# The transformer's preparation moved into the first mixture of experts

## The edit

`prepare` is deleted. Its loads, masks and norm products go into `shared_moe`, as do the statistics of the first 12 tiles of `x` and the normalization of the first 4; the other 12 are normalized in the transformer's first step. The context and the conditioning vector come already transposed from the host (`ctx_t`, `cond_t`), as the other weight layouts do. The buffers they fill belong to a new class `Start`, made ahead of both stages. The four constants of the expert choice are set by GpSimd instead of VectorE, and the transformer's constant rows are set behind its first norm.

```diff
-def shared_moe(nc, x_sb, ident, ins):
+def shared_moe(nc, x_sb, ident, start, ins):
...
+        def preload(sp):
+            sp.dma_start(before[:, :], ins["m1_before"]).then_inc(loaded_before, 16)
+            sp.dma_start(emb_t[:, :], ins["cond_t"]).then_inc(loaded_n, 16)
+            sp.dma_start(n_b[:, :], ins["n_b"]).then_inc(loaded_n, 16)
+            sp.dma_start(m8[:, :], ins["mask"]).then_inc(loaded_n, 16)
+            sp.dma_start(cm8[:, :], ins["cmask"]).then_inc(loaded_n, 16)
+            sp.dma_start(n_w[:, :, :], ins["n_w"]).then_inc(loaded_n, 16)
+            sp.dma_start(w_in[:, SHARED, :, :], ins["m0_in"][SHARED]).then_inc(loaded_shared, 16)
+            sp.dma_start(w_out[:, SHARED, :, :], ins["m0_out"][SHARED]).then_inc(loaded_shared, 16)
+
+        route(nc, x_sb, ident, ins["m0_router"], xn, x_t, probs, "route0", preload)
...
+        ADA_PARTS = ((0, 8), (8, N_ADA))
...
+                sp.dma_start(start.ctx_t[:, :, :], ins["ctx_t"]).then_inc(loaded_r, 16)
+                sp.dma_start(start.rope[:, :, :], ins["rope"]).then_inc(loaded_r, 16)
...
+                nc.gpsimd.memset(zeros[:, :], 0.0).then_inc(constant_set, 1)
+                nc.gpsimd.memset(ones[:, :], 1.0).then_inc(constant_set, 1)
...
                 for t in range(TILES):
                     nc.gpsimd.indirect_dma_start(
                         out=y[:, t, :], out_offset=None, in_=sorted_y[:, :],
-                        in_offset=bass.IndirectOffsetOnAxis(ap=read_row_u[:, t:t + 1], axis=0)).then_inc(gathered, 16)
+                        in_offset=bass.IndirectOffsetOnAxis(ap=read_row_u[:, t:t + 1], axis=0))\
+                        .then_inc(gathered_b[t // QT], 16)
...
+                def ada_products(part):
+                    for a in range(*ADA_PARTS[part]):
+                        last = mm(ada_out[:, a * BATCH:(a + 1) * BATCH], n_w[:, a // 2, a % 2 * D:(a % 2 + 1) * D],
+                                  emb_t[:, :], start=True, stop=True)
+                    last.then_inc(ada_ready, 1)
...
-                pe.wait_ge(loaded, 32 * EXPERTS + 16)
+                pe.wait_ge(loaded_n, 80)
+                ada_products(0)
+                pe.wait_ge(loaded, 32 * NULL)
                 turn_x(0, 0)
                 slots_in_step(step, 2, 2 + FULL)(pe)
                 dense(REST, up, down)
+                ada_products(1)
...
-                dense(REST, hidden, add)
+                for b in REST:
+                    hidden(b)
+                dve.wait_ge(o_free, len(FIRST) + SLOTS + 2)
+                add_expert(0)
+                measure(0)
+                add(REST[0])
+                add_expert(1)
+                measure(1)
+                add(REST[1])
                 dve.wait_ge(o_free, BATCH + SLOTS + 2)
-                dve.wait_ge(gathered, 16 * TILES)
-                for t in range(TILES):
-                    last = v.scalar_tensor_tensor(out=x_sb[:, t, :], in0=y[:, t, :], scalar=weight[:, t:t + 1],
-                                                  in1=x_sb[:, t, :], op0=ALU.mult, op1=ALU.add)
-                last.then_inc(choice, 1)
-                dve.wait_ge(choice, PLACED + 1)
+                add_expert(2)
+                measure(2)
+                dve.wait_ge(rstd_steps, 2)
+                dve.wait_ge(measured, 3)
+                for t in range(QT):
+                    v.tensor_scalar(start.h[:, t, :], x_sb[:, t, :], start.mv[:, t, 0:1], start.rstd[:, t:t + 1],
+                                    ALU.subtract, ALU.mult)
+                add_expert(3)
+                ada = start.ada[:, :, :, :, :].rearrange("p l n g b -> p (l n g) b")
+                gains = start.ada[:, :, :, 0, :].rearrange("p l n b -> p (l n) b")
+                dve.wait_ge(ada_ready, 2)
...
+                if t == "A" and first_step(st):
+                    for rows in ROWS_FIRST:
+                        set_ones(nc.vector, rows).then_inc(rows_set, 1)
...
-            for t in ROWS_FIRST:
-                set_ones(nc.vector, t).then_inc(rows_set, 1)
...
             def step(st):
                 work(st)
-                if st.l is None and st.s0 == -2:
+                if first_step(st):
+                    for t in range(TILES - QT, TILES):
+                        last = nc.vector.bn_stats(start.stats[:, t, :], x_sb[:, t, :])
...
+                    dve.wait_ge(rstd_x_steps, 2)
+                    for t in range(QT, TILES):
+                        last = nc.vector.tensor_scalar(h[:, t, :], x_sb[:, t, :], start.mv[:, t, 0:1],
+                                                       start.rstd[:, t:t + 1], ALU.subtract, ALU.mult)
+                    last.then_inc(x_steps, 1)
+                    dve.wait_ge(x_steps, 3)
                     for t in ROWS_LATER:
                         set_ones(nc.vector, t).then_inc(rows_set, 1)
```

More of the change, by code:

```diff
@@ L729, in loop_steps, with transformer @@
         run(Step(s))
-def transformer(nc, x_sb, ident, passed, ins):
+def transformer(nc, x_sb, ident, start, passed, ins):
     with ExitStack() as ctx:
@@ L735, in transformer @@
         sb, ps, sem = mem.sb, mem.ps, mem.sem
[L737 to L743, removed]
+        h, ctx_t, ada, rope, mask_d, cmask_d = (start.h, start.ctx_t, start.ada, start.rope, start.mask_d,
+                                                start.cmask_d)
         q_hat = [sb(f"q_hat{i}", [P, HEADS, SEQ], BF16) for i in range(2)]
@@ L809, in transformer @@
         w_a_loaded, w_c_loaded, w_e_loaded = sem("w_a_loaded"), sem("w_c_loaded"), sem("w_e_loaded")
+        rstd_x_steps, x_steps = sem("rstd_x_steps"), sem("x_steps")
         n_reads = {"q": 1, "k": PARTS + 1, "cq": 1, "ck": PARTS + 1}
@@ L847, in set_ones, with first_step @@
             return eng.memset(t[64:P, :, :].rearrange("p h t -> p (h t)").bitcast(I32), 0x3F803F80)
+        def first_step(st):
+            return st.l is None and st.s0 == -2
         def c0(st, thread):
@@ L856, in _, with set_up, rstd_rest @@
         def _(pool):
-            set_ones(nc.gpsimd, k_hat[0]).then_inc(setup_done, 1)
+            nc.gpsimd.memset(minus_half[:, :], -0.5).then_inc(setup_done, 1)
             pool.wait_ge(setup_done, 1)
[L859 to L863, removed]
+            def set_up():
+                set_ones(nc.gpsimd, k_hat[0]).then_inc(setup_done, 1)
+                pool.wait_ge(setup_done, 2)
+                nc.gpsimd.memset(v_aug[:, :, :, :, :], 1.0).then_inc(setup_done, 1)
+                nc.gpsimd.memset(cv0[:, :, :], 1.0).then_inc(setup_done, 1)
+                nc.gpsimd.memset(cv1[:, :, :], 1.0).then_inc(setup_done, 1)
+                pool.wait_ge(setup_done, CONSTANTS)
+            def rstd_rest():
+                pool.wait_ge(x_steps, 2)
+                rest = slice(QT, TILES)
+                nc.gpsimd.tensor_scalar(start.rstd[:, rest], start.mv[:, rest, 1], LN_EPS, None, ALU.add)\
+                    .then_inc(rstd_x_steps, 1)
+                pool.wait_ge(rstd_x_steps, 1)
+                nc.gpsimd.tensor_tensor(start.rstd[:, rest], start.rstd[:, rest], start.minus_half[:, rest], ALU.pow)\
+                    .then_inc(rstd_x_steps, 1)
             def rstd_of(st, piece):
@@ L873, in rstd_of @@
                     .then_inc(rstd_done[t], 1)
+                if t == "A" and first_step(st):
+                    pool.wait_ge(rstd_done["A"], 1)
+                    set_up()
             def cut(n):
@@ L893, in run @@
                     nc.gpsimd.tensor_tensor(p[:, 2, :], rest[:, 0:w], p[:, 1, :], ALU.subtract).then_inc(step, 1)
+                    if n == "k" and first_step(st):
+                        rstd_rest()
                 return run
@@ L1063, in values @@
             def values(st, piece, l_ps):
+                if first_step(st):
+                    pe.wait_ge(setup_done, CONSTANTS)
                 wait_l_read(pe, st, ("A", "lnT", 0))
@@ L1190, in pv @@
                 last.then_inc(pv_done, 1)
-            pe.wait_ge(setup_done, CONSTANTS)
             pe.wait_ge(o_cleared, 1)
@@ L1261, in gelu @@
                 return run
-            act.wait_ge(setup_done, CONSTANTS)
             loop_steps(act, run_plan({
@@ L1384, in step @@
                 work(st)
-                if st.l is None and st.s0 == -2:
+                if first_step(st):
+                    for t in range(TILES - QT, TILES):
+                        last = nc.vector.bn_stats(start.stats[:, t, :], x_sb[:, t, :])
+                    last.then_inc(x_steps, 1)
+                    dve.wait_ge(x_steps, 1)
+                    for t in range(TILES - QT, TILES):
+                        last = nc.vector.bn_aggr(start.mv[:, t, :], start.stats[:, t, :])
+                    last.then_inc(x_steps, 1)
+                    dve.wait_ge(rstd_x_steps, 2)
+                    for t in range(QT, TILES):
+                        last = nc.vector.tensor_scalar(h[:, t, :], x_sb[:, t, :], start.mv[:, t, 0:1],
```

(161 more changed lines are left out.)

## The computation

```python
x = x + slot_attention(cond, ctx, _layernorm(x), ...)
x = x + shared_moe(_layernorm(x), w_router, w_up, w_gate, w_down, ws_up, ws_gate, ws_down)
x = x + transformer(_layernorm(x), cond[:, None, :], ctx, mask, cmask, ...)   # 6 layers, 16 heads of 8
x = x + choice_moe(x, Wg, W1, W2)

def _adaln(x, emb, w, b):                 # three per layer
    gb = emb[:, 0, :] @ w.T + b           # the "norm products": 18 pairs of 128x128 by 128x4
    g, be = jnp.split(gb, 2, axis=-1)
    return _ln(x) * (1.0 + g[:, None, :]) + be[:, None, :]
```

## Where the time went without the edit

| | |
|---|---|
| time, median of 3 (lowest to highest) | 2991.83 us (2980.86 to 3001.18) |
| the profiled execution: its time, its span | 2986.04 us, 2984.2 us |
| TensorE, VectorE, ScalarE, GpSimd busy | 88%, 69%, 56%, 23% |
| mean granted clock of TensorE | 0.934 of full speed |
| 333 to 354 us (shared expert, second half): TensorE busy, clock | 21.00 of 21 us, 1.00 |
| 354 to 373 us | 2.46 of 19 us, 0.57 |
| 373 to 390 us (norm products) | 15.52 of 17 us, 0.50 |
| 390 to 436 us (transformer until its first scores) | 9.11 of 46 us, 0.57 |

### One profiled run, no edit

One profiled execution on the slowest core, in us unless ns is written; L12 is line 12 of the kernel. 1 busy time (PEld: TensorE's weight loads), 2 busy tenths in 40 slices (PEclk: granted clock), 3 DMA queues, 4 the chain that ended last, 5 costly groups with the idle time before them and its releaser, 6 DMA issues. The chain is left out here.

```text
span 2984.2 us, 56173 instructions
## 1 busy us (share of the span) xinstructions
PE 2637.3 (88%) x15462; PEld 1198.3 (40%) x15463; DVE 2065.9 (69%) x5181; ACT 1659.0 (56%) x2916; POOL 676.1 (23%) x903
## 2 busy tenths in 40 slices
PE   5659747799999999999999999999999999997698
PEld 3345521234433444333443434434344343432276
DVE  7763446678777877778777787777877778752345
ACT  4642202456666666666666666666666666663244
POOL 4532221212122222212222122221212212111000
PEclk9979856899999999999999999999999999997689
DMA  0013221121222212212122121221212222111000
GB/s 34 1 32 107 76 70 43 48 68 43 64 73 54 78 39 69 73 52 76 40 72 73 50 74 42 73 70 53 65 51 73 59 64 63 48 30 29 11 11 25
DMA packets 82610, 162.12 MB, mean 54 GB/s; under 512 B 28374, under 2 KB 69170, under 8 KB 76754
## 3 DMA queue, kind: packets, MB, share of 16 engines
q1 hardware_dynamic: 81298, 156.49, 18.9%
q0 software_dynamic: 1024, 2.10, 0.2%
HBM read 119.95 MB, written 36.25 MB: 52 GB/s over the span
## 5 line engine op out<-in xcount | busy, mean ns | idle before, releaser
L1241 ACT ACTIVATE tf_probs<-tf_s_ps 128x512 f32<-128x512 f32 x2016 | 1122.8, 595 | 675.5 <-PE tf_s_ps L1152 438.7
L1328 DVE TENSOR_REDUCE tf_neg_maxM<-tf_m_ps 128x1 f32<-128x512 f32 x1536 | 966.9, 682 | 282.7 <-PE tf_m_ps L1124 279.7
L1152 PE MATMUL tf_s_ps<-tf_q_hat,tf_k_hat 76*128 76x512 bf16 x1536 | 530.2, 390 | 90.4 <-DMA tf_q_hat<-tf_max_partsM 50.3
L1124 PE MATMUL tf_m_ps<-tf_k_hat,tf_q_hat 73*128 73x512 bf16 x1536 | 510.6, 395 | 35.8 <-DMA tf_k_hat<-tf_mask_rows 26.2
L1178 PE MATMUL tf_o_ps<-tf_probs,tf_v_aug 128*9 128x512 f32 x3072 | 399.4, 598 | 0.4 <-ACT tf_probs L1241 0.2
L1336 DVE TENSOR_REDUCE tf_neg_maxC<-tf_m_ps 128x3 f32<-128x480 f32 (+2 forms) x552 | 311.0, 615 | 32.8 <-PE tf_m_ps L1135 31.4
L1152 PEld LDWEIGHTS tf_s_ps<-tf_q_hat,tf_k_hat 76*128 76x128 bf16 x1536 | 142.2, 98 | 443.1 <-ACT tf_probs L1241 266.0
L1124 PEld LDWEIGHTS tf_m_ps<-tf_k_hat,tf_q_hat 73*128 73x128 bf16 x1536 | 143.5, 98 | 335.4 <-DVE tf_neg_maxM L1328 195.7
L883 POOL TENSOR_TENSOR tf_roped<-tf_own,tf_partner 128x512 f32<-128x512 f32 (+1 forms) x96 | 103.8, 1081 | 400.5 <-DVE tf_partner L1311 400.5
L1135 PE MATMUL tf_m_ps<-tf_ck_hat,tf_cq_hat 73*128 73x160 bf16 x1536 | 179.6, 239 | 11.9 <-DMA tf_cq_hat<-tf_cq_rows 4.3
L1135 PEld LDWEIGHTS tf_m_ps<-tf_ck_hat,tf_cq_hat 73*128 73x128 bf16 x1536 | 118.6, 99 | 143.3 <-DVE tf_neg_maxC L1336 63.6
(11 more groups left out here) (349 smaller groups left out, 3498.7 us busy)
## 6 DMA issues: line engine op xcount, KB each, us to landing
tf_q_hat<-tf_q_rows SPq DMA_DIRECT2D x24, 1152.0 KB
tf_k_hat<-tf_k_rows SPq DMA_DIRECT2D x72, 384.0 KB
tf_cq_hat<-tf_cq_rows SPq DMA_DIRECT2D x24, 1152.0 KB
tf_q_rows<-tf_parts_q SPq DMA_DIRECT2D x24, 384.0 KB, 2.6
tf_k_rows<-tf_parts_k SPq DMA_DIRECT2D x24, 384.0 KB, 2.5
tf_cq_rows<-tf_parts_cq SPq DMA_DIRECT2D x24, 384.0 KB, 2.5
tf_ck_hat<-tf_ck_rows SPq DMA_DIRECT2D x72, 120.0 KB
moe_w_in<-in_m_in_dram SPq DMA_DIRECT2D x8, 512.0 KB, 6.9
```

The costliest lines, as they stand in the source:

```text
L1124: mm(m_banks[st.bank_of("M", piece)][:, :], q_hat[b][0:ROWS_MAX, head, q * P:(q + 1) * P], k_hat[b][0:ROWS_MAX, head, :], start=True, stop ...
L1152: last = mm(out[:, :], k_hat[b][0:ROWS_ALL, head, kt * P:(kt + 1) * P], q_hat[b][0:ROWS_ALL, head, :], start=True, stop=True)
L1241: nc.scalar.activation(probs[c % PROBS][:, :], s_banks[st.bank_of("S", piece)][:, :], ACT.Exp)\
L1328: nc.vector.tensor_reduce(neg_max["M"][:, piece[2]:piece[2] + 1], m_banks[st.bank_of("M", piece)][:, :], AX.X, ALU.max, negate=True).then_ ...
```

## Measured

The kernel now needs 0.99% less time.

The kernel with the change took 2961.24 us, the median of 4 runs (2954.75 to 2962.89); the kernel before took 2992.07 us beside it (2980.86 to 3001.18). The ratio is 0.9901, 95% interval 0.9875 to 0.9928, so between 21.5 and 37.4 us were won (0.0072 and 0.0125 of 2992). The profiled execution has a span of 2958.3 us at a mean granted clock of 0.938, against 2984.2 us at 0.934.

What follows compares the result with a forecast made beforehand. Where the change acts, the prediction took latency as the bound: two blocks in sequence, with TensorE, VectorE and DMA taking turns. Gains of 26 + 3.5 + 1 = 30.5 us gave 2961 us, range 2949 to 2973.

Steps and rivals of the forecast that it cites:

- The serial stretch between the last dense product and the transformer: Between expert stage and transformer: with preparation no longer a block, the transformer begins near 364.2 instead of 390.3, 26 us gained.
- The norm products at two clocks: Behind the last dense product: 56 of 72 passes take 6 us at clock 1.00, 12 at 0.50; 9 taken.
- One 3.5 us memset moves from ahead of the transformer's first statistics to behind them: At the transformer's start: a 3.47 us memset no longer stands before the first statistics, 3.5 us gained.
- The choice of experts and the 16 early passes: Expert choice: a load wait at 220.20 and 1.3 us of memsets, against 16 early passes (2 to 3 us); net gain about 1.
- The scalings and memsets deferred into the transformer: Inside the transformer: 12 scalings (3.2 us) and four memsets end just as the first rows arrive, charged nothing.
- The rival forecast: Attention: deferred work upsets the order of 24 units in six layers, 48 us lost against 30.5 won, 3009 us; no own chance.
- the two other terms: Transformer's start and expert choice: 3.5 us from the moved memset and about 1 us net from the expert choice.

## Looking back

### Why the prediction was right in its time and wrong in two of its steps

The prediction was 2961 us, from 30.5 us of gain. 2961.24 us was measured. Its likeliest outcome was a gain of over 1%, with a chance of 0.52; the ratio of 0.9901 falls just inside 1%, to which it gave 0.45.

**The serial stretch between the last dense product and the transformer: right, and it is the main cause.** Before, the statistics and scaling of `x`, the loads and 72 passes of norm products stood there one behind the other, mostly with one engine waiting for another. It was put at 26 us of gain; the traces show 36.24 us before and 9.22 us after, 27.0. With the norm products alone put into a block of their own behind the experts the stretch was 23.42 us and the kernel took 2970.42 us, ratio 0.9949 (0.9934 to 0.9964) against 0.9901 (0.9875 to 0.9928) for the change. So the place of the norm products carries 14.2 us and the work moved under the experts 12.8 us.

**The norm products at two clocks: right.** The prediction took 9 us for the 56 passes left behind the last product, between 6 at a clock of 1.00 and 12 at 0.50; they took 8.25 us at a mean of 0.74. The engine begins them warm, straight behind the dense products, and the clock falls while they run, though TensorE is busy 8.21 of 8.30 us. The same passes behind a gap of 6.87 us ran at 0.50 from first to last, 15.49 us for 72. The Trainium skill's page "TensorE: Matmul & The Clock Gate", section "What's actually happening", says that the gate follows how busy the engine has been recently. The traces agree for the dense products (21.00 of 21 us busy at 1.00); for the narrow passes they do not, if busy is what the profile counts so: 15.49 of 15.60 us busy, and granted 0.50.

**One 3.5 us memset moves from ahead of the transformer's first statistics to behind them, worth 3.5 us: wrong, nothing was won.** The time from the block's begin to the sending of the keys' rows was 26.58 us before and 26.64 us after. The prediction moved one memset of VectorE and overlooked that the change moves GpSimd's memsets of 3.51 and 2.05 us as well. Before, they ran beside VectorE's own memset, which took 3.47 us; now they run beside the four scalings that everything waits for, and those took 5.78 us instead of 1.12. With GpSimd's memsets held back until the scalings were done they took 1.12 us, and the keys' rows were sent after 21.86 us; with the old order put back, 1.11 us and 26.48 us. In the kernel with the change two of the scalings lasted 3.61 and 3.42 us, to the end of the 3.51 us memset, and the other two 2.11 and 1.93 us, to the end of the 2.05 us one; before, each took 0.34 to 0.35 us. The Trainium skill's page "SBUF — State Buffer", section "Who interferes with whom", says that VectorE in a 2-port mode, which `tensor_scalar` can enter, contends with GpSimd for a shared pair of ports: whoever issues first gets the pair for its whole instruction, and the other fully blocks. The trace agrees in the lengths, as the scalings wait out the memsets; in which mode they ran, and who issued first (370.53 and 370.56 us), it does not show.

**The choice of experts and the 16 early passes, put together at a gain of about 1 us: wrong in sign, and partly open.** Without the wait for a load, TensorE did begin the ranking products 2.0 us earlier (21.50 us after the routing's first statistics instead of 23.49). But the 32 passes behind them took 6.83 us instead of 4.90, at a granted clock of 0.50 in the window from 219 to 229 us where the kernel before had 0.67 (6.83 or 6.84 us in all five traces with the change), so the ranks came no sooner and the first dense product stands at 34.40 us instead of 34.37. A gain upstream was eaten by a clock that rose later against the work. Then the shared expert's second half, behind the slots, came 2.1 us later (104.03 us after the first dense product instead of 101.92). With all norm products behind the last dense product it did not (102.01), yet in one kernel with the 16 early passes it did not either (101.89). In that kernel the dense products were at full speed 3.3 us after their first instead of 6.5 us, so TensorE was 1.5 us earlier at the passes and they fitted into its wait for the first slot's rows. Where the clock rose late they put the first slot back by 0.6 to 1.0 us; the rest was lost at the lower clock inside the slots, and whether the passes cause that stays open.

**The scalings and memsets deferred into the transformer, charged nothing: right to half a us.** They end at 413.8 us, with the first scores at 412.68 us, so VectorE begins 1.15 us behind TensorE instead of 0.62 us, half a us lost. The rival forecast, that the deferred work upsets the order of the attention's 24 units and each loses 2 us, did not come: from the first scores to the end of the transformer it is 2388.28 us against 2391.77.

The parts that the traces show come to 24.9 us at the start of the transformer, not 30.5, and the two profiled executions differ by 25.9 us. The rest of the 30.8 us between the medians lies within the interval (21.5 to 37.4) and within the spread of a stage that nobody changed: 2385.10 to 2397.80 us in six traces. That the forecast met the time to 0.2 us is luck: the gain in the stretch was 1 us more than put, but the 4.5 us of the two other terms were not there, and the slots lost 2.1 us.

### What to carry to other kernels

Work that depends on nothing in the stream (weights by a condition, masks, tables) should not have a block of its own between two stages: what it costs there is its waits and a TensorE at the lower clock. Here the stretch between the stages was 36.24 us long, while the block's 72 passes at the full clock would take some 8 us (an estimate from 1.85 us for 16 of them). Narrow passes go straight behind dense ones, since behind a gap of 6.87 us each took 215 ns, and straight behind the dense products 147 ns on average.

When a fill is moved out of the way, look at what runs on the other of VectorE and GpSimd at its new place: memsets of 3.5 and 2.1 us beside four short scalings on the critical path took back all that was won, and one more wait for GpSimd gave 4.8 us back up to the sending of the keys' rows (one trace).

### What the runs showed that was not expected

Narrow passes (128x128 weights, 4 columns) never lifted the clock in these traces: 15.5 us of nearly unbroken work at 0.50 in two kernels, and behind dense products the clock fell under them, to a mean of 0.74 over 56 passes and 0.61 over 72. With all 72 behind, the 16 passes more cost 4.55 us, 284 ns each, more than the 215 ns of a pass at the lower clock. An estimate from 116 ns (1.85 us for 16 passes at 1.00) and 215 ns gives some 38 passes at the full clock in the kernel after and some 27 in the one with all 72 behind: the moment at which the clock falls differs from run to run too (the same 56 passes took 8.25, 8.33 and 8.99 us in three traces).

The attention's 2390 us spread over 12.7 us between traces of the same code, so on this kernel a change under 10 us cannot be judged by single whole times, only by the stretch it touches.

GpSimd's memset of 3.51 us stretched VectorE's scalings but not VectorE's own memset, which took 3.47 us beside it and 3.47 us alone.
